# A decoder layer on one core: gate and up products in plain fp32 instead of three fp32r parts each

### Which function is being tuned?

```python
def _expert(x, Wg, Wu, Wd):
    return jax.nn.silu(x @ Wg.T) * (x @ Wu.T) @ Wd.T
shared = _expert(x, Wg_s, Wu_s, Wd_s)
logits = jnp.einsum('bsh,eh->bse', x, Wr) + rb
probs = jax.nn.sigmoid(logits)
scores, idx = jax.lax.top_k(probs, TOP_K)                # TOP_K = 2 of 8
cw = (jax.nn.one_hot(idx, E_ROUTED, dtype=x.dtype) * scores[..., None]).sum(-2)
out = shared
for e in range(E_ROUTED):
    out = out + cw[..., e:e + 1] * _expert(x, Wg[e], Wu[e], Wd[e])
...
x = _layernorm(x + _L0_attn_ref(...), axis=-1)           # a selection of rows
x = _layernorm(x + _L0_xattn_ref(x, ctx_1024, ...), axis=-1)   # cross attention, 16 heads of 8
x = _layernorm(x + _L0_ffn_ref(x, ...), axis=-1)
```

### What does the change do?

Each gate or up chunk becomes one product of the fp32 weights and the fp32 x2, four an expert instead of twelve. The high and low tiles of weights and x2, their semaphores, GpSimd's splitting of weights and the splitting of x2 on VectorE and ScalarE are gone. The wait for the weights' parts becomes a wait for the weights' load, and the wait for x2's high part a wait for the plain copy of x2.

```diff
-            def split_weights(i):
-
-                e = i // 2
-                w, hi, lo, name = ((wg_sb, wg_hi, wg_lo, "wg"), (wu_sb, wu_hi, wu_lo, "wu"))[i % 2]
-                if i < 2:
-                    pool.wait_ge(ld[name], 16)
-                link(nc.gpsimd.tensor_copy(hi[:, e, :], w[:, e, :]))
-                nc.gpsimd.tensor_tensor(lo[:, e, :], w[:, e, :], hi[:, e, :].bitcast(F32), ALU.subtract).then_inc(w_lo, 1)
...
-                for i in range(done, min(2 * FFNS, done + (0, 3, 3, 3, 3, 3, 3, 0)[g])):
-                    split_weights(i)
-                    done = i + 1
...
             def copy_x2t():
                 act.wait_ge(chain_full, 4)
                 nc.scalar.copy(x2t[:, 1, :], e_bank[2][:, 0:T]).then_inc(x2t_ready, 1)
-                nc.scalar.copy(x2t_hi[:, 1, :], e_bank[2][:, 0:T]).then_inc(x2t_hi_ready, 1)
...
-            def split_x2t():
-
+            def copy_x2t():
                 src = chain_src("x2T", 0)
-                nc.vector.tensor_copy(x2t_hi[:, 0, :], src[:, 0:T]).then_inc(x2t_hi_ready, 1)
-                dve.wait_ge(x2t_hi_ready, 1)
-                nc.vector.tensor_tensor(x2t_lo[:, 0, :], src[:, 0:T], x2t_hi[:, 0, :].bitcast(F32),
-                                        ALU.subtract).then_inc(x2t_split, 1)
                 nc.vector.tensor_copy(x2t[:, 0, :], src[:, 0:T]).then_inc(x2t_ready, 1)
-
-            def x2_low():
-                dve.wait_ge(x2t_ready, 2)
-                dve.wait_ge(x2t_hi_ready, 2)
-                nc.vector.tensor_tensor(x2t_lo[:, 1, :], x2t[:, 1, :], x2t_hi[:, 1, :].bitcast(F32),
-                                        ALU.subtract).then_inc(x2t_split, 1)
...
             def up(part, f):
                 b, e = divmod(f, FFNS)
-                if f == 0 and part == "gate":
-                    pe.wait_ge(w_lo, 2 * FFNS)
-                    pe.wait_ge(maxima, STEPS_ATT)
-                pe.wait_ge(x2t_hi_ready, b + 1)
-                hi, lo, dst, full, used = {"gate": (wg_hi, wg_lo, g_bank, g_full, silu_done),
-                                           "up": (wu_hi, wu_lo, u_bank, u_full, hidden_ready)}[part]
+                w, name, dst, full, used = {"gate": (wg_sb, "wg", g_bank, g_full, silu_done),
+                                            "up": (wu_sb, "wu", u_bank, u_full, hidden_ready)}[part]
+                if f == 0:
+                    pe.wait_ge(ld[name], 16)
+                    if part == "gate":
+                        pe.wait_ge(maxima, STEPS_ATT)
+                pe.wait_ge(x2t_ready, b + 1)
                 if f >= 2:
                     pe.wait_ge(used, f - 1)
                 for c in range(IC):
-                    for k, (w, x) in enumerate(((hi, x2t_hi), (lo, x2t_hi), (hi, x2t_lo))):
-                        if k == 2:
-                            pe.wait_ge(x2t_split, b + 1)
-                        last = nc.tensor.matmul(dst[f % 2][:, T * c:T * c + T], w[:, e, P * c:P * c + P], x[:, b, :],
-                                                start=(k == 0), stop=(k == 2))
+                    last = nc.tensor.matmul(dst[f % 2][:, T * c:T * c + T], w[:, e, P * c:P * c + P], x2t[:, b, :],
+                                            start=True, stop=True)
                 last.then_inc(full, 1)
```

More of the change, by code:

```diff
@@ L117, in decoder_layer @@
         wd_sb = sb("wd_sb", [P, FFNS, IC, D])
-        wg_hi, wg_lo, wu_hi, wu_lo = (sb(n, [P, FFNS, INNER], F32R) for n in ("wg_hi", "wg_lo", "wu_hi", "wu_lo"))
         ident = sb("ident", [P, P])
@@ L170, in decoder_layer @@
         x2t = sb("x2t", [P, B, T])
-        x2t_hi, x2t_lo = sb("x2t_hi", [P, B, T], F32R), sb("x2t_lo", [P, B, T], F32R)
         logits = sb("logits", [P, TT, EXPERTS])
@@ L229, in decoder_layer @@
         h_ready, ht_ready, attn_ready = sem("h_ready"), sem("ht_ready"), sem("attn_ready")
-        x2_ready, x2t_ready, x2t_hi_ready, x2t_split, logits_ready, e_neg_ready = (
-            sem(n) for n in ("x2_ready", "x2t_ready", "x2t_hi_ready", "x2t_split", "logits_ready", "e_neg_ready"))
-        w_lo = sem("w_lo")
+        x2_ready, x2t_ready, logits_ready, e_neg_ready = (sem(n) for n in ("x2_ready", "x2t_ready", "logits_ready", "e_neg_ready"))
         g_full, u_full, y_full = sem("g_full"), sem("u_full"), sem("y_full")
@@ L366, in split_q @@
                 nc.gpsimd.tensor_tensor(q_lo[:, b, :], q_sb[:, b, :], q_hi[:, b, :].bitcast(F32), ALU.subtract).then_inc(q_lo_ready, 1)
-            done = 0
             split_q(0)
@@ L888, in _ @@
             normalize(x2, pre_ln, 0, 1, x2_ready)
-            split_x2t()
+            copy_x2t()
             add_router_bias(0)
@@ L907, in _ @@
                     normalize(x2, pre_ln, TT, 2, x2_ready)
-                if n == CHAIN_AT[1][3]:
-                    x2_low()
                 if n == CHAIN_AT[1][4]:
@@ L1139, in router @@
                 pe.wait_ge(x2t_ready, b + 1)
-                if b == 1:
-                    pe.wait_ge(x2t_hi_ready, 2)
                 for t in range(TT):
```

### What did one profiled run look like?

One profiled execution on the slowest core, in us unless ns is written; L12 is line 12 of the kernel. 1 busy time (PEld: TensorE's weight loads), 2 busy tenths in 40 slices (PEclk: granted clock), 3 DMA queues, 4 the chain that ended last, 5 costly groups with the idle time before them and its releaser, 6 DMA issues.

```text
span 120.0 us, 2690 instructions
## 1 busy us (share of the span) xinstructions
PE 112.8 (94%) x982; PEld 86.4 (72%) x982; DVE 92.0 (77%) x194; ACT 73.7 (61%) x161; POOL 51.4 (43%) x105
## 2 busy tenths in 40 slices
PE   5998999899999999999999999999999999999920
PEld 5976756685455654655566577999999999999920
DVE  6599599987888888988852357975996799965672
ACT  0866685586988978988767573445465524645200
POOL 7952033489798938669302000222433204422211
PEclk9999999999999999999999999999999999999999
DMA  1847698000000000000000000000000000100001
GB/s 39 257 142 267 193 428 343 3 0 0 3 8 0 0 0 5 0 0 5 0 0 0 5 0 0 0 0 5 0 0 0 3 0 8 44 0 0 5 0 44
DMA packets 2877, 5.43 MB, mean 45 GB/s; under 512 B 432, under 2 KB 2224, under 8 KB 2480
## 3 DMA queue, kind: packets, MB, share of 16 engines
q1 hardware_dynamic: 2000, 4.40, 10.6%
q10 hardware_dynamic: 864, 0.85, 2.1%
HBM read 4.99 MB, written 0.26 MB: 44 GB/s over the span
## 4 chain that ended last, share of the span: by engine, by line
PE 81%; issue 5%; DVE 5%; DMA 4%; ACT 1%; POOLq 1%; POOL 1%; DVEq 0%
PE ring L1162 21%; PE o_bank L1086 15%; PE e_bank L1179 11%; PE ring L1028 9%; PE e_bank L1062 7%; DMA x_sb<-x_rows_dram 4%; PE e_bank L945 2%; PE e_bank L1071 2%; PE e_bank L928 2%; PE o_bank L928 1%; PE e_bank L946 1%; PE e_bank L950 1%; PE e_bank L1074 1%; PE e_bank L1123 1%; PE e_bank L982 1%
## 5 line engine op out<-in xcount | busy, mean ns | idle before, releaser
L876 DVE TENSOR_REDUCE neg_max<-ring 128x2 f32<-128x1024 f32 x32 | 38.2, 1222 | 6.0 <-PE ring L1028 5.8
L514 ACT ACTIVATE probs<-e_bank 128x512 f32<-128x512 f32 x64 | 34.3, 596 | 8.6 <-PE e_bank L1062 8.0
L407 POOL TENSOR_TENSOR x<-x,scaled 128x256 f32<-128x256 f32 x14 | 10.4, 744 | 30.7 <-ACT scaled L558 17.8
L1086 PE MATMUL o_bank<-probs,v_aug 128*32 128x256 f32 x256 | 20.2, 391 | 0.0
L1062 PE MATMUL e_bank<-q_max,k_band 32*128 32x256 f32 x128 | 18.8, 325 | 0.3 <-ACT q_max L505 0.3
L1179 PE MATMUL e_bank<-wd_sb,ctx_sb 128*128 128x128 f32 x140 | 18.3, 274 | 0.0
L1179 PEld LDWEIGHTS e_bank<-wd_sb,ctx_sb 128*128 128x128 f32 x140 | 17.0, 191 | 0.0
L1028 PE MATMUL ring<-k_band,q_band 32*128 32x512 f32 x64 | 16.0, 494 | 0.0
L818 DVE SCALAR_TENSOR_TENSOR silu<-tanh_sb,ring 128x512 f32<-128x512 f32 x18 | 12.3, 684 | 4.7 <-ACT tanh_sb L542 4.4
L826 DVE TENSOR_TENSOR ctx_sb<-ring,silu 128x512 f32<-128x512 f32 x18 | 12.4, 691 | 3.6 <-PE e_bank L1179 3.2
L558 ACT ACTIVATE scaled<-e_bank,weight 128x128 f32<-128x128 f32 x24 | 7.5, 366 | 11.8 <-PE e_bank L1179 11.8
(11 more groups left out here) (172 smaller groups left out, 203.6 us busy)
## 6 DMA issues: line engine op xcount, KB each, us to landing
wg_sb<-w_gate_dram SPq DMA_DIRECT2D x1, 1152.0 KB, 5.0
wu_sb<-w_up_dram SPq DMA_DIRECT2D x1, 1152.0 KB, 8.6
wd_sb<-w_down_dram SPq DMA_DIRECT2D x1, 1152.0 KB, 10.9
ctx_sb<-ctx_t_dram ACTq DMA_DIRECT2D x2, 256.0 KB, 5.5
flip_sb<-x_flip_dram SPq DMA_DIRECT2D x2, 128.0 KB, 5.1
x_sb<-x_rows_dram ACTq DMA_DIRECT2D x1, 128.0 KB, 4.3
x_sb<-x_rows_dram SPq DMA_DIRECT2D x1, 128.0 KB, 5.2
out_dram<-x SPq DMA_DIRECT2D x1, 128.0 KB, 1.8
```

The source lines that it names most:

```text
L407: nc.gpsimd.tensor_tensor(x2_b, x2_b, scaled[:, m % 2, :], ALU.add).then_inc(added, 1)
L514: nc.scalar.activation(probs[:, w % 3, 2 * jp + half, :, :], src[:, :].rearrange("p (c t) -> p c t", c=2), ACT.Exp, scale=SCALE).then_inc( ...
L876: nc.vector.tensor_reduce(neg_max[:, g, t, 2 * jp:2 * jp + 2], ring[n % 2][:, :, :], AX.X, ALU.max, negate=True).then_inc(maxima, 1)
L1086: last = nc.tensor.matmul(o_bank[32 * j:32 * j + 32, 0:T], v_aug[:, b, 2 * cp + cc, 4 * I_OF[s] + j, :], probs[:, w % 3, j, cc, :], start= ...
```

### What were the times without the change?

| quantity | value |
|---|---|
| time, median of 3 runs | 121.64 us (121.59 to 122.12) |
| the profiled execution: its own time | 121.73 us |
| the profiled execution: its span | 120.0 us |
| TensorE matmul (PE), busy | 112.8 us, 94% of the span |
| TensorE weight load (PEld), busy | 86.4 us, 72% |
| VectorE (DVE), busy | 92.0 us, 77% |
| ScalarE (ACT), busy | 73.7 us, 61% |
| GpSimd (POOL), busy | 51.4 us, 43% |
| granted TensorE clock, mean | 0.998 of full speed |

### What happened to the run time?

Change in run time: +4.5%.

The changed kernel takes 127.23 us (median of 4 runs, 127.13 to 127.61), against 121.73 us before (4 runs, 121.59 to 122.12): a ratio of 1.045, 95% interval 1.042 to 1.049. It is 5.50 us slower. The profiled execution took 127.14 us, its span is 125.4 us, 5.4 us longer than before, at the same mean granted clock of 0.998.

The account below looks back on a forecast made before the run. The prediction took TensorE to bound the expert stretch: 72 plain products at 0.075 to 0.09 us more add 5.4 to 6.5 us, with nothing sure returned. 121.64 + 5.6 gave 127.2 us, range 126.0 to 128.4, chance of slower 0.96.

Parts of the forecast that it names:

- Feed-forward is TensorE's alone: From 76 to about 112 us the chain of waits is TensorE alone, 2.31 us an expert; other engines have room.
- A plain fp32 product costs 0.43 to 0.445 us, more than three passes: Gate and up products: each plain 128x256 product costs 0.075 to 0.09 us more than three fp32r passes at 0.355 us.
- The splits are off the path: GpSimd's weight splits are seldom late, its maxima waiting 5.8 us for VectorE; x2's split runs beside TensorE work.
- The few tenths that attention might have gained: Attention, ahead of the experts: expected to keep its time, or gain a few tenths of a us.
- The strongest way to the other side: If GpSimd's splits hold up attention, 6.0 us idle ahead of VectorE's maxima go: about 121.2 us; chance of faster 0.02.
- The sum: Whole kernel: 121.64 us before plus 5.6 us for the dearer products, or 127.2 us.
- its own 5.4 to 6.5 us: Added TensorE time over 18 experts of four products, 72 x 0.075 to 72 x 0.09 us, all on the path.
- The tail behind the last product: Kernel's end: the last expert's tail from the gate product on was to stay unchanged.

### Why was the prediction right?

The main cause: a plain fp32 product of 128 x 256 takes 0.4325 us of TensorE, and the three fp32r passes that it replaces (fp32r is the type of the high and low parts) took 1.42 / 4 = 0.355 us, 0.118 us each. Feed-forward has 72 such products, and TensorE works there without a gap, so 72 x 0.0775 = 5.6 us were to be expected; 5.50 us were measured (121.73 to 127.23 us). With the plain products alone, the splits all kept, the kernel took 127.10 us.

- *Feed-forward is TensorE's alone.* Held. Before, the blocks of products followed each other without a gap, 2.31 us an expert; after, 2.62 us, again without a gap; the chain of waits of the kernel before leaves TensorE at 110.5 us. TensorE is recorded busy in all of 34 us out of 34 between 78 and 112 us in both kernels. A fourth fp32r pass for each product made the kernel 8.27 us slower of the 8.5 us that its 72 passes take.
- *A plain fp32 product costs 0.43 to 0.445 us, more than three passes.* Held; it was 0.4325 us. The price was read from another product of the same shape and type, the query projection at 0.43 us, and checked on the down products: four of 128 columns in 0.89 us, doubled to 256 columns 0.445 us. The rows of the same form came nearer than the doubled ones. The Trainium skill says in "FP8 and Floating Point Precision", section "TensorE Precision Notes", that true fp32 takes four passes through the array. The trace shows two matmul records a product, and so does not show four passes singly. Four passes at the price of the fp32r pass here, 0.118 us, would by this estimate be 0.47 us a product, and with four of them the kernel took 129.96 us, not 127.23: by the rows, a plain product is 3.66 such passes, so counting passes would have overstated the loss by half.
- *The splits are off the path.* Held. With the splits alone taken away, all but the first expert's, the kernel took 121.85 us against 121.69 us, ratio 1.001 (0.999 to 1.002). What GpSimd gave up, 19.5 us of recorded work, became waiting: for VectorE's maxima it waits 26.5 us between 20 and 66 us instead of 5.8. The few tenths that attention might have gained did not come: the trace of the changed kernel has the first gate product 0.10 us earlier, but it is 0.12 us ahead at 22 us already, before the first weight split of the kernel before at 28.27 us, and with the splits all kept and the products plain it starts at 66.80 us, no later than without them (66.84 us).
- *The strongest way to the other side, attention freed of 6.0 us ahead of VectorE's maxima.* It fell. Those 6.0 us are still 6.0 us after the change; VectorE waits there for score products, not for GpSimd.
- *The sum.* 121.64 + 5.6 = 127.2 us was predicted. The prediction took 5.6 us from the lower part of its own 5.4 to 6.5 us without saying why; the block after bears it out, with 72 x 0.0775 = 5.58 us. Between that and the 5.4 us of span lie the 0.10 us by which the profiled execution of the changed kernel was ahead before the first gate product, and one block: gate and up at 101.11 us of the kernel before took 1.60 us and not 1.42, and so cost only 0.13 us more instead of 0.31. Some hundredths in other blocks go the other way. The tail behind the last product kept its time, as predicted: the 0.30 us that the end grew is the last expert's block.
- That the cost is TensorE's time and not the later arrival of one operand is shown by half a change: with the gate alone in plain fp32 the kernel took 124.36 us, 2.67 us or half of the loss.

### What carries over to other kernels?

Where TensorE is the chain, price a product by the distance of its starts in the chain of waits, taken from a product of the same shape and type, not by the number of instructions and not by the lengths of records: here the products fell from twelve to four an expert and the summed lengths of their records from 62.0 to 55.1 us, and the kernel got 4.5% slower. Busy times of groups add up only when the groups are cut alike before and after. Here three fp32r passes beat one plain fp32 product, as the parts were made by engines that wait anyway; a fourth pass turned the balance (129.96 against 127.23 us). Work taken from an engine that waits for the bottleneck came back as waiting time: GpSimd's wait for the maxima grew from 5.8 to 26.5 us between 20 and 66 us.

### What did the runs show of the hardware that was not expected?

A plain fp32 product is recorded as two matmuls of 256 columns that start 0.216 us apart, half of which is 0.108 us; an fp32r pass of 256 columns takes 0.118 us (1.42 / 12 and 1.89 / 16), about 9% more. In a stretch of 34 us the weight loads are recorded busy 33.91 us with fp32r passes and 31.42 us with plain products. The window from 78 to 112 us of the kernel before; the columns are the busy us and the records of PE, PEld, DVE, ACT and POOL, then the granted clock, the DMA share and GB/s:

```profile
78.00:112.00 34.00, 34.00 (x297) 33.91 (x296) 26.18 (x61) 17.16 (x43) 11.06 (x15) 1.00 0.02 5
```

The same stretch of the kernel after:

```profile
78.00:112.00 34.00, 34.00 (x214) 31.42 (x213) 23.47 (x57) 15.15 (x37) 9.81 (x14) 1.00 0.02 5
```

The clock is granted in full in both, 2.4 GHz, so it is not the clock. One could think that the load of new weights for each pass sets the pace of the fp32r passes. The kernel before has fp32r passes of 512 columns too, each with new weights (L945 and L946, on the high and low parts of the keys; the granted clock there is 1.00):

```profile
19.74 0.24 PE e_bank L945
19.98 0.24 PE e_bank L946
...
20.44 0.24 PE e_bank L945
20.68 0.23 PE e_bank L946
```

These took 0.23 to 0.24 us each, twice the 0.118 us of 256 columns: the time goes with the columns, which speaks against a fixed price of a load. No run isolates what the 9% are, and that stays open. The Trainium skill gives, in "TensorE: Matmul & The Clock Gate", section "Back-to-back issue gap", columns / 2.4 + 2.5 ns for an isolated product at the full clock, 109 ns at 256 columns. Half of one of the plain product's two records, 108 ns, agrees with that; the fp32r pass, 118 ns, is above it.
